# Four graph layers in one kernel: the hypergraph stage of the first batch is also run under layer 0's last chunk, and single adjacency entries are gathered from DRAM

### What is the reference?

```python
h = jnp.maximum(_layernorm(x), 0.0)
x = x + L0(h, adj)   # 8 Euler steps: h += dt*(alph*0.5*(adj@h - h) + h@w_eff - h + x0)
h = jnp.maximum(_layernorm(x), 0.0)
x = x + L1(h, adj)   # graph attention: Wh = h@W, masked softmax of leaky(s1+s2), times Wh     ("gat")
h = jnp.maximum(_layernorm(x), 0.0)
x = x + L2(h, adj)   # 256 edges src->dst, A0 = adj                                            ("edge")
#   e = sum(leaky(Xq[src] + Xq[dst]) * a) + log(adj[src, dst] + 1e-8); softmax over the edges
#   of one src; Y = segment_sum(attn * Xv[dst], src); Y @ W_out.T
h = jnp.maximum(_layernorm(x), 0.0)
x = x + L3(h, adj)   # L_norm@h@Wc, layernorm, relu, residual                                  ("cheb")
#   4-head attention masked by adj > 0                                                         ("att")
#   layernorm(x1 + o@Wo), then gelu MLP and layernorm                                          ("ffn")
return x
```

### Which lines change?

- The edge stage's memory and steps are moved to functions of their own (`pair_memory`, `edge_memory`, `edge_stage`), so that `with_layers` in layer 0's last chunk can run gat and edge of batch 0. The gat steps begin earlier in that chunk, and there are two places for steps in each slot of levels 1 and 2.
- `pick_adj`, its one-hot rows of destinations and the DVE reduction are gone. POOL starts one indirect DMA for each of the two edge tiles, which fetches the 128 entries from `adj` in DRAM. DVE makes one half of `edge_pick`, POOL the other.
- The head copies P transposed first, and PE starts the square of P ahead of `w_eff`; the low part of P transposed is made behind. The polynomial and the bias terms go between the four batches of the first chunk.
- The eigenvalue quotient and the transposes of `adj` for the Laplacian move from level 0 to the product slots of the last chunk.
- `FILL_ORDER` begins with gat of batch 1 instead of edge of batch 0; `ORDER`, `FILL_ORDER` and `DRAIN_ORDER` are new for all engines. The att stage keeps the banks that edge and ffn had and the other way round. Waits that others imply are left out.

```diff
+
+    def sb(name, shape):
+        return keep.enter_context(nc.sbuf_tensor(name, shape, F32))
+
+    g = Shared(xA=sb("gat_xin", [P, NT, D]), zA=sb("gat_z", [P, NT, D]), WhA=sb("gat_whs", [P, NT, D + 2]),
+               x2=sb("x2", [P, NT, D]), hTA=sb("gat_hTs", [P, N]), small=sb("gat_small", [P, 8, NT]),
+               stat=sb("gat_stat", [P, NT, 6]), mv=sb("gat_mv", [P, NT, 2]), rs=sb("gat_rs", [P, 4, NT]))
+    return g
+
+
+def pair_memory(nc, g):
...
+    def on_tensor(pe):
+        def edge_gather(n, half):
+            if half == 0:
+                ready(pe, "edge_hlo", n)
+                need(pe, sem("ffn_y3"), min(n - 2, B) if isinstance(n, int) else n - 2)
+            for t in (2 * half, 2 * half + 1):
+                for i, part in enumerate([h2_hi, h2_lo]):
+                    mm = nc.tensor.matmul(b0[:], part[:, t, :], k.edge_pick[:, t, :], start=(t == 0 and i == 0),
+                                          stop=(t == NT - 1 and i == 1))
+            if half:
+                mm.then_inc(sem("edge_gathered"), 1)
+
+        def edge_x(n):
+            ready(pe, "edge_hg", n)
+            nc.tensor.matmul(b1[:, 0:E], W["WlinT"][:], hg[:, 0:E], start=True, stop=True).then_inc(sem("edge_x"), 1)
+
...
+        def edge_den(n):
+            ready(pe, "edge_exp", n)
+            for e in range(ET):
+                for f in range(ET):
+                    mm = nc.tensor.matmul(b0[:, e * H:e * H + H], k.same_src[:, f, cols(e)],
+                                          small[:, 2, f * H:f * H + H], start=(f == 0), stop=(f == ET - 1))
+            mm.then_inc(sem("edge_den"), 1)
+
+        def edge_scatter(n):
+            ready(pe, "edge_u", n)
+            for e in range(ET):
+                mm = nc.tensor.matmul(b0[:], U[:, cols(e)], k.src_rows[:, e, :], start=(e == 0),
+                                      stop=(e == ET - 1))
+            mm.then_inc(sem("edge_scattered"), 1)
+
+        def edge_out(n):
+            ready(pe, "edge_yT", n)
+            for t in range(NT):
+                mm = nc.tensor.matmul(b1[:, cols(t)], YT[:, cols(t)], W["WoutT"][:], start=True, stop=True)
+            mm.then_inc(sem("edge_outed"), 1)
+
...
@@ -316,17 +525,17 @@
             mm.then_inc(sem("gat_s2"), 1)
 
         def gat_eturn(n, t):
-            ready(pe, "gat_exp", n, t + 1, NT)
-            if t == 1:
-                ready(pe, "gat_T", n, NT, NT)
-            elif t > 1:
+            if t < 2:
+                ready(pe, "gat_exp", n, t + 1, NT)
+            if t > 1:
                 ready(pe, "gat_eT", n, t - 1, NT)
             for s in range(NT):
                 mm = nc.tensor.transpose([a0, a1][t % 2][:, cols(s)], g.T[:, t, cols(s)], k.ident[:])
             mm.then_inc(sem("gat_eturn"), 1)
 
         def gat_pv(n, half):
-            ready(pe, "gat_eT", n, NT, NT)
+            if half == 0:
+                ready(pe, "gat_eT", n, NT, NT)
             for t in (2 * half, 2 * half + 1):
...
@@ -473,6 +682,10 @@
                     load_x(b)
                 if ch == 0:
                     sp.wait_ge(sem("p_cube"), NT)
+                if ch == NCH - 1:
+                    for t in range(NT):
+                        sp.wait_ge(kept_sem(f"l0_stored{t}"), 16)
+                    gat["load_x"](0)
                 for t in range(NT):
                     need(sp, kept_sem(f"l0_stored{t}"), ch * 16)
                     load(by_batch(xres[:, t, :]), chunk_dram(t_in["x"], ch, t), f"l0_res{t}")
@@ -480,10 +693,7 @@
                     for dst, src in edge_loads:
                         load(dst, src, "edge_loaded")
                 if ch == NCH - 1:
-                    sp.wait_ge(sem("u_ready"), 2 * B)
-                    for t in range(NT):
-                        sp.wait_ge(kept_sem(f"l0_stored{t}"), 16)
-                    gat["load_x"](0)
+                    gat["load_x"](1)
                 for t in range(NT):
                     sp.wait_ge(sem(f"l0_final{t}"), ch + 1)
...
@@ -511,15 +721,20 @@
                                         ).then_inc(sem("x0_bias"), 1)
 
             def edge_tables():
+                pool.wait_ge(sem("edge_f"), 2)
                 nc.gpsimd.iota(node_row[:], [[1, N]], base=0, channel_multiplier=0,
                                allow_small_or_imprecise_dtypes=True).then_inc(sem("node_numbers"), 1)
-                pool.wait_ge(sem("edge_f"), 2)
                 pool.wait_ge(sem("node_numbers"), 2)
                 for e in range(ET):
                     nc.gpsimd.tensor_scalar(k.same_src[:, e, :], edge_f[:, 0, :], edge_c[:, 0, e:e + 1], None,
                                             ALU.is_equal).then_inc(sem("rows"), 1)
                     nc.gpsimd.tensor_scalar(k.src_rows[:, e, :], node_row[:], edge_c[:, 0, e:e + 1], None,
                                             ALU.is_equal).then_inc(sem("rows"), 1)
+                pool.wait_ge(sem("entry"), 2)
+                for e in range(ET):
+                    nc.gpsimd.indirect_dma_start(
+                        a0e[:, e:e + 1], None, t_in["adj"].rearrange("n (m o) -> (n m) o", o=1),
+                        bass.IndirectOffsetOnAxis(ap=entry_i[:, e:e + 1], axis=0)).then_inc(sem("edge_weight"), 16)
 
             nc.gpsimd.memset(k.ones[:], 1.0).then_inc(sem("zeroed"), 1)
             nc.gpsimd.memset(k.ident[:], 0.0).then_inc(sem("zeroed"), 1)
@@ -546,6 +761,8 @@
                 for b in range((ch + 1) * CB, min((ch + 2) * CB, B)):
                     scale_bias(b)
                     pool.wait_ge(sem("bias"), 2 * BLOCKS * NT)
+                if ch == NCH - 1:
+                    gat["gat_rstd"](0)
                 for t in range(NT):
                     pool.wait_ge(sem(f"l0_res{t}"), 16 * (ch + 1))
...
-            for half in range(2):
-                for t in range(NT):
-                    nc.gpsimd.tensor_scalar(k.edge_pick[:, t, half * E:half * E + E], edge_f[:, half, :],
-                                            node_col[:, t:t + 1], None, ALU.is_equal).then_inc(sem("pick"), 1)
-            for e in range(ET):
-                nc.gpsimd.tensor_scalar(dst_rows[:, e, :], node_row[:], edge_c[:, 1, e:e + 1], None,
-                                        ALU.is_equal).then_inc(sem("rows"), 1)
+            for t in range(NT):
+                nc.gpsimd.tensor_scalar(k.edge_pick[:, t, E:], edge_f[:, 1, :], node_col[:, t:t + 1], None,
+                                        ALU.is_equal).then_inc(sem("pick"), 1)
             for t in range(NT):
                 gat[f"gat_low{t}"](0)
-            pool.wait_ge(sem("adj_picked"), ET)
-            nc.gpsimd.tensor_tensor(k.edge_pick[:, :, 0:E], k.edge_pick[:, :, 0:E].bitcast(F32), k.edge_pick[:, :, E:].bitcast(F32), ALU.add
-                                    ).then_inc(sem("pick"), 1)
+            edge["edge_rstd"](0)
+            edge["edge_lo"](0)
 
         @block.scalar
         def _(act):
-            gat = k.gat_steps.ACT(act)
+            gat, edge = k.gat_steps.ACT(act), k.edge_steps.ACT(act)
 
             def relu(b):
                 u = b % CB
@@ -626,41 +837,51 @@
...
@@ -782,11 +1007,14 @@
                     nc.vector.tensor_copy(W[n][:], bank[0][:, (i + 1) * P:(i + 2) * P]).then_inc(sem("wT"), 1)
                 nc.vector.tensor_copy(FR[:, 0, :], bank[1][:, 0:P]).then_inc(sem("FR"), 1)
 
-            def p_turned(s):
+            def keep_p(s):
                 dve.wait_ge(sem("p_turned"), s + 1)
+                nc.vector.tensor_copy(PT[:, s, :], bank[4 + s][:]).then_inc(sem("PT"), 1)
+
+            def p_low(s):
                 dve.wait_ge(sem("PT_hi"), s + 1)
-                nc.vector.tensor_copy(PT[:, s, :], bank[4 + s][:]).then_inc(sem("PT"), 1)
-                nc.vector.tensor_tensor(PT_lo[:, s, :], bank[4 + s][:], PT_hi[:, s, :].bitcast(F32), ALU.subtract
+                dve.wait_ge(sem("PT"), s + 1)
+                nc.vector.tensor_tensor(PT_lo[:, s, :], PT[:, s, :], PT_hi[:, s, :].bitcast(F32), ALU.subtract
                                         ).then_inc(sem("PT_lo"), 1)
...
                 nc.vector.tensor_copy(edge_c[:], edge_ci[:]).then_inc(sem("edge_f"), 1)
-
-            def edge_weights():
-
-                dve.wait_ge(sem("rows"), 3 * ET)
-                for e in range(ET):
-                    dve.wait_ge(sem("adj_picked"), e + 1)
-                    nc.vector.tensor_tensor_reduce(junk[:, e, :], bank[4 + e][:], dst_rows[:, e, :], 1.0, 0.0,
-                                                   ALU.mult, ALU.add, a0e[:, e:e + 1]
-                                                   ).then_inc(sem("edge_weight"), 1)
+                dve.wait_ge(sem("edge_f"), 2)
+                nc.vector.scalar_tensor_tensor(entry_f[:], edge_c[:, 0, :], float(N), edge_c[:, 1, :], ALU.mult, ALU.add
+                                               ).then_inc(sem("entry"), 1)
+                dve.wait_ge(sem("entry"), 1)
+                nc.vector.tensor_copy(entry_i[:], entry_f[:]).then_inc(sem("entry"), 1)
+
```

(226 more changed lines are left out.)

784 lines of the change are left out of this document (383 added, 401 removed).

### What does the profiler show before the change?

The page is one execution under the profiler, slowest core; times in us unless marked ns, Lnnn a source line. Parts: engine busy times, 40 slices in busy tenths (PEclk is TensorE's granted clock), DMA queues, the critical chain, the costliest instruction groups (busy, mean ns, idle before and its releaser), DMA issues. The chain is left out here.

```text
span 1310.8 us, 24758 instructions
## 1 busy us (share of the span) xinstructions
PE 1159.2 (88%) x7517; PEld 905.1 (69%) x7517; DVE 791.7 (60%) x2832; ACT 764.0 (58%) x1628; POOL 465.6 (36%) x577
## 2 busy tenths in 40 slices
PE   4989999999996957899998999999999999999763
PEld 3658879888884945676776777777777677666542
DVE  6633213212323525688788888888888888877642
ACT  4213324334211313488788788788888878877770
POOL 4203005003123213235445545634634554543423
PEclk7989999999988978699999999999999999999995
DMA  4001020020200000232423423332432342333320
GB/s 118 13 20 42 25 72 1 26 73 1 65 9 1 17 24 17 63 100 74 113 55 93 113 64 88 104 90 64 118 88 64 104 112 56 96 97 94 100 65 17
DMA packets 123748, 83.68 MB, mean 64 GB/s; under 512 B 13216, under 2 KB 106784, under 8 KB 123680
## 3 DMA queue, kind: packets, MB, share of 16 engines
q1 hardware_dynamic: 123680, 82.82, 23.4%
HBM read 28.25 MB, written 20.97 MB: 38 GB/s over the span
## 5 line engine op out<-in xcount | busy, mean ns | idle before, releaser
L1779 ACT ACTIVATE att_Es<-att_Ts,att_small 128x512 f32<-128x512 f32 x256 | 184.9, 722 | 36.0 <-DVE att_small L1924 33.7
L1924 DVE CUSTOM_DVE_ANT_0 att_Ts<-bank,mask_att 128x512 f32<-128x512 f32 x256 | 173.7, 683 | 49.9 <-PE bank L2005 49.3
L2106 PE MATMUL bank<-ident,att_Es 128*128 128x128 f32 x1024 | 156.0, 275 | 22.2 <-ACT att_PTs L1787 21.2
L1787 ACT COPY att_PTs<-bank 128x512 f32<-128x512 f32 x256 | 148.5, 580 | 37.2 <-PE bank L2106 35.2
L2106 PEld LDWEIGHTS bank<-ident,att_Es 128*128 128x128 f32 x1024 | 119.4, 141 | 63.4 <-issue 29.5
L2005 PE MATMUL bank<-K_parts,Q_parts 128*128 128x512 f32 x256 | 123.3, 492 | 0.0
L502 POOL TENSOR_SCALAR l_rs<-l_mv 128x4 f32<-128x4 f32 x16 | 6.9, 432 | 242.5 <-DVE l_mv L712 242.3
L726 DVE TENSOR_TENSOR P_row<-bank,l_bias 128x512 f32<-128x512 f32 x32 | 22.1, 691 | 115.4 <-PE bank L1119 94.1
L1605 POOL TENSOR_SCALAR n_rs<-n_mv 128x4 f32<-128x4 f32 x48 | 12.2, 255 | 182.5 <-DVE n_mv L1600 181.1
L1109 PE MATMUL bank<-G,x0T 128*128 128x128 f32 x384 | 76.0, 280 | 1.1 <-DVE U2T L721 1.0
L1109 PE MATMUL bank<-G,U1T 128*128 128x128 f32 x384 | 75.1, 278 | 0.0
(11 more groups left out here) (301 smaller groups left out, 3028.0 us busy)
## 6 DMA issues: line engine op xcount, KB each, us to landing
Q_parts<-q_hi SPq DMA_DIRECT2D x128, 64.0 KB, 2.0
Q_parts<-q_lo SPq DMA_DIRECT2D x128, 64.0 KB, 2.0
K_parts<-k_hi SPq DMA_DIRECT2D x128, 64.0 KB, 2.0
K_parts<-k_lo SPq DMA_DIRECT2D x128, 64.0 KB, 2.0
l_x<-in_x SPq DMA_DIRECT2D x16, 256.0 KB, 3.0
P2T<-in_x SPq DMA_DIRECT2D x16, 256.0 KB, 4.6
x_after_l<-P2T SPq DMA_DIRECT2D x16, 256.0 KB, 2.3
gat_xin<-x_after_l SPq DMA_DIRECT2D x16, 256.0 KB, 3.1
```

The costliest lines, as they stand in the source:

```text
L1779: nc.scalar.activation(att_E[:, j % RING_E, :], att_T[:, j % RING_T, :], ACT.Exp, scale=-1.0, bias=att_small[:, 0, j:j + 1], accum_out=att ...
L1787: nc.scalar.copy(att_PT[:, i // NT, :, cols(i % NT)], c2[:].rearrange("p (s q) -> p s q", q=P)).then_inc(sem("att_pt"), 1)
L1924: nc.vector.tensor_tensor_reduce(att_T[:, j % RING_T, :], [c0, c1][j % 2][:], k.mask_att[:, j % NT, :], -QK_SCALE, HUGE, ALU.add, ALU.min, ...
L2106: mm = nc.tensor.transpose(c2[:, cols(s)], att_E[:, i % RING_E, cols(s)], k.ident[:])
```

### How long did it take before?

| | us |
|---|---|
| median of 3 runs (1305.80 to 1310.01) | 1309.01 |
| time of the profiled execution | 1312.6 |
| its span in the trace | 1310.8 |
| PE busy | 1159.2 (88%) |
| DVE busy | 791.7 (60%) |
| ACT busy | 764.0 (58%) |
| POOL busy | 465.6 (36%) |

### What was expected?

PE was taken to bound layer 0 and the repeated part, busy 598.6 of 640 us from 560 to 1200 us. Terms of minus 21, 6, 7 and 4 us gave 1309 - 38 = 1271 us, range 1254 to 1289.

### Did it help?

New time over old: 0.9711, so faster.

| | us |
|---|---|
| median of 4 runs after (1270.22 to 1273.02) | 1272.01 |
| median of 4 runs before, on the same chips | 1309.51 |
| ratio after to before | 0.9711, 95% interval 0.9682 to 0.9740 |
| span of the profiled execution after | 1271.2 |

The account below looks back on a forecast made before the run.

Parts of the forecast that it names:

- The gather: Layer 0's last chunk: PE's 9.8 us wait for one-hot rows and 8.6 us of picking go, plus clock; minus 21 us.
- clock part: Stretch around the hole in layer 0's last chunk, at granted clock 0.86: another 3 us back once the hole closes.
- The head: Before and in the first chunk: 4.0 us wait leaves PE's path, polynomial moves from a 4.8 us wait; minus 6 us.
- The edge stage under the last chunk: Batch 0's edge steps leave the fill: fill perhaps 20 us shorter, last chunk about 8 us work and 5 us waits longer; minus 7.
- The repeated part: Pipeline rounds with only about 41 us of idle PE in 640: new orders and fewer waits give minus 4 us, least certain.

### Why was the prediction right, and where its terms missed?

**Main cause.** The kernel went from 1309.5 to 1272.0 us, and the largest part of that is the adjacency entries: fetching them by two indirect DMAs, with nothing else changed, took the kernel from 1309.6 to 1290.0 us, 19.6 us. PE had waited 9.8 us for the one-hot rows and then spent 8.6 us on the products that pick the entries; both are gone. The new head, together with the earlier gat steps and smaller moves in layer 0, gave another 11.5 us, the new orders of the pipeline 6.1 us. Putting back the waits that were left out cost 2.0 us, inside the noise. Moving the edge stage of batch 0 under layer 0's last chunk changed the time by +1.6 us, which is also noise: with the orders of before, that part gave nothing. Added up, these parts are the 37.6 us between the kernel before and the changed one. The new orders were run only with the stage under the chunk, so whether they gain by the move is not shown.

**The gather, forecast 21 us, measured 19.6 us: right, its clock part too large.** The forecast added a 9.8 us wait of PE, 8.6 us of picking matmuls and 3 us of clock. With the gather alone layer 0's last chunk took 93.7 instead of 113.3 us at a granted clock of 0.98 instead of 0.92. PE's idle time fell by 9.4 us and its busy time by 10.2 us; behind the 8.6 us of picking, that leaves about 1.6 us for the clock where 3 were forecast. This step could be read off one stretch, because a wait and the work behind it vanished together on an engine that was otherwise hardly idle there (12.9 us in 113.3, the wait included), and because nothing else had been hidden behind the hole. The indirect DMAs landed 2.2 to 2.7 us after issue and some 34 us before anyone read them.

**The head, forecast 6 us, measured 9.5 us in the traces and 11.5 us in the medians: the term was too small.** The forecast took off PE's wait of 4.0 us for the low part of P transposed and a part of a 4.8 us wait in the first chunk. That mechanism held: PE now waits 1.3 us for P transposed itself. But the whole head starts earlier. The first product of P with a batch began at 52.8 us before and at 44.6 us after, and the first chunk ended at 156.8 us instead of 166.3 us with the new head and the edge stage still in the fill. Two waits of PE went that the forecast did not count, one of 3.8 us for the step matrix P itself and one of 2.4 us ahead of `w_eff` (PE's waits of the kernel before, until 52 us):

```profile
PE bank L1039 <- DVE P_row L769: 3.8, 1, 3.8
PE bank L1053 <- DVE FR L783: 2.4, 1, 2.4
```

The first went because DVE had normalised the first batches ahead of building P, and builds P first in the changed kernel, 5.3 us earlier (DVE's first step of P, before and after):

```profile
12.15 1.67 DVE L764 TENSOR_SCALAR P_row<-adj,sg 128x512 f32<-128x512 f32 x4
```

```profile
6.83 1.67 DVE L989 TENSOR_SCALAR P_row<-adj,sg 128x512 f32<-128x512 f32 x4 [2.83 <-issue]
```

A part came back as new waits, and over the whole first chunk PE's idle time fell by 6.0 us: as much as was forecast, but in part through other waits, so that this match is luck. The other 3.5 us of the 9.5 are what the forecast left out here: the busy time of the same 700 matmuls, at a granted clock of 0.95 instead of 0.93 in the chunk. From 20 to 40 us it was 0.72 before and 0.88 in the changed kernel. What the medians show beyond the 9.5 us is not assigned to a part of the change.

**The edge stage under the last chunk, forecast 7 us, measured nothing: this step failed.** It set a fill shorter by 20 us against a chunk longer by 13 us. Both sizes were wrong. The chunk grew by only 5.2 us, nearly all of it PE work (99.35 against 94.36 us busy); the 5 us of waits that were feared did not come, since PE's idle time in the chunk is 1.0 us without the edge stage and 1.3 us with it. The stretch from the end of layer 0 to DVE's last edge step of batch 1 shrank by only 4.3 us, from 75.5 to 71.2 us. The forecast measured the chain of batch 0, which ended 40 us behind layer 0, and took half of it as gain. But beside that chain ran the gat stage of batch 1, and it was just as long: with the edge stage of batch 0 in the fill, DVE began the last gat step of batch 1 41.0 us behind the end of layer 0 (479.14 against 438.1 us), without it still 35.7 us (477.87 against 442.2 us). DVE's two steps, in the fill with batch 0's edge stage and without it:

```profile
479.14 1.13 DVE L525 SCALAR_TENSOR_TENSOR x<-bank,gat_small,gat_xin 128x128 f32<-128x128 f32 x4 [1.74 <-PE bank L572]
```

```profile
477.87 1.12 DVE L525 SCALAR_TENSOR_TENSOR x<-bank,gat_small,gat_xin 128x128 f32<-128x128 f32 x4 [8.45 <-PE bank L572]
```

The idle time did not vanish, it changed its owner: DVE idles 8.45 us ahead of this step without the edge stage and 1.74 us with it. DVE's last edge step of batch 0 came 30 us earlier (445.8 instead of 475.4 us), but the batch's first attention mask came at 515.4 instead of 515.6 us. The order has the mask behind the edge stage of batch 1, and DVE began the Chebyshev statistics of batch 0 only at 468.0 us, behind gat steps of batch 1. With the new fill order the mask came at 510.4 us, and with the waits left out as well at 512.8 us, so 3 to 5 us earlier. Whether an order that starts batch 0's Chebyshev and attention steps at once would make use of it was not tried.

**The repeated part, forecast 4 us, measured 7.1 us in the traces: right in direction, too small, and the gain is not where the forecast looked.** With the new orders and all waits kept, the kernel took 6.1 us less than with the old orders. The forecast argued from the 41 us of idle PE in the whole part. But once the pipeline is full, a round takes 46.8 us in either order (eight rounds: 374.7 and 374.6 us), and PE's idle time in those rounds rose from 18.5 to 21.9 us while its busy time fell by 3.5 us. The three rounds before them, of batches 4 to 6, shrank from 145.7 to 140.1 us. Up to 1.9 us of this varies between executions, since another kernel with the old orders took 143.8 us for them, and about 1 us is eight products that the new order runs ahead of the stretch. With the old orders PE waited 4.2 us for DVE's `att_oTs` in these rounds, 2.1 us of it at one time, a wait that is gone. Which neighbours in the order did it was not isolated. That orders and not left-out waits did it is shown: from batch 3 to batch 14 the kernel takes 514.7 us with all waits back, 513.6 us without them, 520.4 us with the old orders.

**The sum.** 1271 us was forecast and 1272.0 us measured, but this agreement is largely luck, for the errors of the terms cancel. By the medians the gather term was 1.4 us too large and the edge term 8.6 us (7 less against 1.6 more), together 10.0 us. The head term was 5.5 us too small (6 against 11.5) and the one for orders and waits 4.1 us (4 against 8.1), together 9.6 us.

### What carries over to other kernels?

Price a hole on an otherwise full engine by the wait and the work behind it together, and look whether anything else is hidden behind it; that is the safest term of a sum. When a stage is taken out of a pipeline's fill, do not measure the chain that is moved but the next longest chain that runs beside it: here the two ended within a few us of each other and no gain could be measured, although the moved stage finished 30 us earlier. A result that is ready sooner can be of no use as long as the order of its readers stays as it was. And before a gain is put down to a new order of a repeated part, compare single rounds: here all of it fell in the rounds in which the pipeline had just filled.

### What did the runs show of the hardware that was not expected?

A wait that another one implies costs next to nothing: leaving out several dozen waits per batch on four engines changed eleven rounds from 514.7 to 513.6 us. And what the profile reads as PE's busy time is not fixed by the instructions, nor does it follow the time: the same eight rounds read 356.2 us (2579 matmuls) in one order and 352.7 us (2578) in another, both at a granted clock of 1.00 and both 46.8 us long each. Where the granted clock differs, the same matmuls do take longer: the first 258 behind layer 0 were busy for 53.2 us at 0.75 and for 47.4 us at 0.82.
